# Softmax scaling moved from GpSimd's passes over the probabilities to VectorE on the value product

## The diff under test

GpSimd's multiplications of the probabilities are gone; TensorE transposes the plain exponentials, group by group, as soon as each group's four are done. VectorE spreads the reciprocal of each head's sum, times the gate, over 32 columns (rwide, 100 x 512), TensorE transposes that in four transposes into the bank p_pt[0], ScalarE copies it to rb (128 x 400), and VectorE multiplies the value product by rb in a pass of its own before it adds memt. The rounding of att to att_hi moves from VectorE to ScalarE, where it stands after twelve of the sixteen exponentials of the next item.

```diff
--- before.py
+++ after.py
@@ -823,8 +823,10 @@
         nmax = sb("nmax", [T, NH])
         sums = sb("sums", [T, NH])
         rsum = sb("rsum", [T, NH])
+        rwide = sb("rwide", [T, HG, HP, HD])
         pt = sb("pt", [T, NH, T])
         att = sb("att", [P, HG, T])
+        rb = sb("rb", [P, HG, T])
         att_hi, att_lo = sb("att_hi", [P, HG, T], F32R), sb("att_lo", [P, HG, T], F32R)
         x1 = sb("x1", [T, D])
         xres = sb("xres", [T, D])
...
...
@@ -988,14 +991,6 @@
                         nc.gpsimd.tensor_tensor(cn_lo[:, CV:CF, :], cn_raw[:, CV:CF, :], f32(cn_hi[:, CV:CF, :]), ALU.subtract)
                         nc.gpsimd.tensor_tensor(cn_lo[0:CR, CF, :], cn_raw[0:CR, CF, :], f32(cn_hi[0:CR, CF, :]),
                                                 ALU.subtract).then_inc(cnlop_ok, 1)
-                    b = i + 2
-                    if there(b):
-                        pool.wait_ge(rsum_ok, b + 1)
-                        for n in range(HG):
-                            h = slice(n * HP, (n + 1) * HP)
-                            nc.gpsimd.tensor_tensor(sc[:, h, :], sc[:, h, :],
-                                                    rsum[:, h].unsqueeze(2).to_broadcast([T, HP, T]),
-                                                    ALU.mult).then_inc(prob_ok, 1)
                     if final(i):
                         norm.centroid_power(pool)
                         norm.scale(pool, 0)
@@ -1006,11 +1001,17 @@
                         pool.wait_ge(var_ok, b + 1)
                         nc.gpsimd.tensor_tensor(rstd[:], rstd[:], npow[0:T, 0:1], ALU.pow).then_inc(rstd_ok, 1)
 
-                pool.wait_ge(ld_bo, DMA)
+                pool.wait_ge(ld_wo, 2 * DMA)
                 steps(pool, step)
 
             @block.scalar
             def _(act):
+                def att_split(b):
+                    act.wait_ge(sum_ok, b + 1)
+                    if after(b, 1):
+                        act.wait_ge(o_ok, b)
+                    nc.scalar.activation(att_hi[:], att[:], ACT.Copy).then_inc(ahi_ok, 1)
+
                 def step(i):
                     if final(i):
                         norm.centroid_squares(act)
@@ -1026,6 +1027,11 @@
                             act.wait_ge(pt_ok, HG * b + n + 1)
                             nc.scalar.activation(pt[:, n * HP:(n + 1) * HP, :].rearrange("k h q -> k (h q)"),
                                                  p_pt[n % 2][0:T, 0:HP * T], ACT.Copy).then_inc(ptev_ok, 1)
+                        act.wait_ge(rt_ok, b + 1)
+                        if after(b, 1):
+                            act.wait_ge(scaled_ok, b)
+                        nc.scalar.activation(rb[:].rearrange("p g t -> p (g t)"), p_pt[0][:, 0:HG * T],
+                                             ACT.Copy).then_inc(rtev_ok, 1)
                     b = i
                     if there(b):
                         act.wait_ge(xt_ok, b + 1)
@@ -1035,11 +1041,16 @@
                                              ACT.Copy).then_inc(xthi_ok, 1)
                     b = i + 2
                     if there(b):
-                        act.wait_ge(nmax_ok, b + 1)
+                        act.wait_ge(nmax_ok, 2 * (b + 1))
                         for h in range(NH):
+                            if h == NH - HG and there(b - 1):
+                                att_split(b - 1)
                             last = nc.scalar.activation(sc[:, h, :], sc[:, h, :], ACT.Exp, bias=nmax[:, h:h + 1],
                                                         scale=SCALE, accum_out=sums[:, h:h + 1])
-                        last.then_inc(exp_ok, 1)
+                            if h % HP == HP - 1:
+                                last.then_inc(exp_ok, 1)
+                    elif there(b - 1):
+                        att_split(b - 1)
                     b = i
                     if there(b):
                         act.wait_ge(x1_ok, b + 1)
...
@@ -1092,8 +1103,8 @@
                             nc.vector.tensor_tensor(sc[:, h, :].rearrange("q h k -> q (h k)"), p_s[n][0:T, 0:HP * T],
                                                     rel[:, h, :].rearrange("q h k -> q (h k)"), ALU.add).then_inc(add_ok, 1)
                         dve.wait_ge(add_ok, HG * (b + 1))
-                        nc.vector.tensor_reduce(nmax[:], sc[:], axis=AX_X, op=ALU.max).then_inc(max_ok, 1)
-                        dve.wait_ge(max_ok, b + 1)
+                        nc.vector.tensor_reduce(nmax[:], sc[:], axis=AX_X, op=ALU.max).then_inc(nmax_ok, 1)
+                        dve.wait_ge(nmax_ok, 2 * b + 1)
                         nc.vector.tensor_scalar(nmax[:], nmax[:], -SCALE, None, ALU.mult).then_inc(nmax_ok, 1)
                     b = i
                     if there(b):
@@ -1130,21 +1141,25 @@
                     b = i + 1
                     if there(b):
                         dve.wait_ge(pv_ok, b + 1)
+                        dve.wait_ge(rtev_ok, b + 1)
+                        nc.vector.tensor_tensor(att[:].rearrange("p g t -> p (g t)"), p_att[:, 0:HG * T],
+                                                rb[:].rearrange("p g t -> p (g t)"), ALU.mult).then_inc(scaled_ok, 1)
+                        dve.wait_ge(scaled_ok, b + 1)
                         dve.wait_ge(ld_mem, DMA * (b + 1))
-                        nc.vector.tensor_tensor(att[:].rearrange("p g t -> p (g t)"), p_att[:, 0:HG * T],
-                                                memt[:].rearrange("p g t -> p (g t)"), ALU.add).then_inc(sum_ok, 1)
-                        dve.wait_ge(sum_ok, b + 1)
+                        nc.vector.tensor_tensor(att[:], att[:], memt[:], ALU.add).then_inc(sum_ok, 1)
+                        dve.wait_ge(ahi_ok, b + 1)
                         if after(b, 1):
                             dve.wait_ge(o_ok, b)
-                        nc.vector.tensor_copy(att_hi[:], att[:]).then_inc(ahi_ok, 1)
-                        dve.wait_ge(ahi_ok, b + 1)
                         nc.vector.tensor_tensor(att_lo[:], att[:], f32(att_hi[:]), ALU.subtract).then_inc(alo_ok, 1)
                     b = i + 2
                     if there(b):
-                        dve.wait_ge(exp_ok, b + 1)
-                        nc.vector.reciprocal(rsum[:], sums[:]).then_inc(rec_ok, 1)
-                        dve.wait_ge(rec_ok, b + 1)
-                        nc.vector.tensor_scalar(rsum[:], rsum[:], gate[0:T, 2:3], None, ALU.mult).then_inc(rsum_ok, 1)
+                        dve.wait_ge(exp_ok, HG * (b + 1))
+                        if after(b, 1):
+                            dve.wait_ge(rt_ok, b)
+                        nc.vector.reciprocal(rsum[:], sums[:]).then_inc(rsum_ok, 1)
+                        dve.wait_ge(rsum_ok, 2 * b + 1)
+                        nc.vector.tensor_scalar(rwide[:], rsum[:].rearrange("q (o j) -> q o j", j=HP).unsqueeze(3).to_broadcast([T, HG, HP, HD]),
+                                                gate[0:T, 2:3], None, ALU.mult).then_inc(rsum_ok, 1)
                     b = i
                     if there(b):
                         dve.wait_ge(cnhi_ok, b + 1)
@@ -1209,15 +1224,25 @@
 
                 def softmax_t(b, part):
                     for n in part:
-                        pe.wait_ge(prob_ok, HG * b + n + 1)
+                        pe.wait_ge(exp_ok, HG * b + n + 1)
                         if n >= 2:
                             pe.wait_ge(ptev_ok, HG * b + n - 1)
+                        elif n == 0 and after(b, 1):
+                            pe.wait_ge(rtev_ok, b)
                         elif after(b, 1):
-                            pe.wait_ge(ptev_ok, HG * (b - 1) + n + 3)
+                            pe.wait_ge(ptev_ok, HG * b)
                         for j in range(HP):
                             last = nc.tensor.transpose(p_pt[n % 2][0:T, j * T:(j + 1) * T], sc[:, n * HP + j, :],
                                                        ident[0:T, 0:T])
                         last.then_inc(pt_ok, 1)
+
+                def sums_t(b):
+                    pe.wait_ge(rsum_ok, 2 * (b + 1))
+                    pe.wait_ge(ptev_ok, HG * b + 3)
+                    for o in range(HG):
+                        last = nc.tensor.transpose(p_pt[0][:, o * T:(o + 1) * T],
+                                                   rwide[:, o].rearrange("q j d -> q (j d)"), ident[0:T, 0:T])
+                    last.then_inc(rt_ok, 1)
 
                 def attention(b):
                     pe.wait_ge(ld_v, DMA * (b + 1))
@@ -1301,7 +1326,7 @@
                 def step(i):
 
                     for stage, b in ((scores, i + 2), (lambda b: softmax_t(b, range(2)), i + 1), (x1_t, i),
-                                     (lambda b: softmax_t(b, range(2, HG)), i + 1), (down, i - 1), (attention, i + 1), (up, i),
+                                     (lambda b: softmax_t(b, range(2, HG)), i + 1), (sums_t, i + 1), (down, i - 1), (attention, i + 1), (up, i),
```

(13 more changed lines are left out.)

## The computation

```python
scores = (q @ k.T + rel(q)) / sqrt(32)             # 16 heads, 100 x 100 each
attn = softmax(scores)
local_ctx = attn @ v                               # 100 x 32 for a head
combined = gate * local_ctx + (1 - gate) * global_attn
x = x + combined @ Wo.T + bo
ctx = ctx_1024                                     # 722 x 512 for an item
x = x + gelu(layernorm(x) @ ctx.T) @ ctx
```

## Where the time went without the edit

| | |
|---|---|
| time, median of 3 runs | 1867.83 us (1865.69 to 1879.41) |
| span of the profiled execution | 1871.6 us |
| PE (TensorE) busy | 1699.9 us, 91% |
| PEld (weight load) busy | 1495.1 us, 80% |
| DVE (VectorE) busy | 1157.3 us, 62% |
| ACT (ScalarE) busy | 799.3 us, 43% |
| POOL (GpSimd) busy | 582.8 us, 31% |

### Its profile

One profiled execution on the slowest core, in us unless ns is written; L12 is line 12 of the kernel. 1 busy time (PEld: TensorE's weight loads), 2 busy tenths in 40 slices (PEclk: granted clock), 3 DMA queues, 4 the chain that ended last, 5 costly groups with the idle time before them and its releaser, 6 DMA issues. The chain is left out here.

```text
span 1871.6 us, 29514 instructions
## 1 busy us (share of the span) xinstructions
PE 1699.9 (91%) x9672; PEld 1495.1 (80%) x9672; DVE 1157.3 (62%) x1910; ACT 799.3 (43%) x2079; POOL 582.8 (31%) x395
## 2 busy tenths in 40 slices
PE   3999999999878888888888888789999999999997
PEld 3989888999746666666666666579999999999997
DVE  7887875111168888898788888755444535444432
ACT  3334332111167777777677776344222222222211
POOL 3000001000067778886777777522000000000000
PEclk9999998555579899998898999889999999999999
DMA  4545533643467677777676776433001010110010
GB/s 133 140 127 160 149 111 124 180 144 131 149 199 225 216 244 229 236 227 236 214 238 216 226 238 204 129 106 109 27 28 53 24 32 27 28 53 23 14 36 27
DMA packets 182814, 253.22 MB, mean 135 GB/s; under 512 B 78979, under 2 KB 107779, under 8 KB 182351
## 3 DMA queue, kind: packets, MB, share of 16 engines
q1 hardware_dynamic: 182734, 252.17, 43.8%
HBM read 185.77 MB, written 64.72 MB: 134 GB/s over the span
## 5 line engine op out<-in xcount | busy, mean ns | idle before, releaser
L1608 DVE TENSOR_TENSOR arena<-arena,p_pg 128x400 f32<-128x400 f32 x128 | 73.0, 570 | 318.1 <-ACT arena L1508 315.3
L1508 ACT ACTIVATE arena<-p_ph,p_b_col 128x400 f32<-128x400 f32 x128 | 76.2, 595 | 389.1 <-PE p_ph L55 387.3
L996 POOL TENSOR_TENSOR p_sc<-p_sc,p_rsum 100x400 f32<-100x400 f32 x128 | 150.6, 1205 | 230.9 <-DVE p_rsum L1147 230.9
L1040 ACT ACTIVATE p_sc<-p_sc,p_nmax 100x100 f32<-100x100 f32 x512 | 185.9, 365 | 40.2 <-DVE p_nmax L1097 40.2
L793 PE MATMUL p_pr<-p_rel,p_q_bd 128*128 128x100 f32 x800 | 187.8, 439 | 2.3 <-PEq L320 2.3
L793 PEld LDWEIGHTS p_pr<-p_rel,p_q_bd 128*128 128x128 f32 x800 | 187.6, 331 | 2.7 <-issue 2.7
L53 PE MATMUL p_pout<-p_hg_hi,p_w_lo 128*128 128x400 f32 x512 | 183.2, 358 | 0.9 <-DVE p_hg_lo L1614 0.8
L53 PE MATMUL p_ph<-p_xnt_hi,p_w_lo 128*128 128x400 f32 x512 | 178.0, 348 | 0.0
L54 PE MATMUL p_ph<-p_xnt_lo,p_w_hi 128*128 128x400 f32 x512 | 177.2, 346 | 0.0
L55 PE MATMUL p_ph<-p_xnt_hi,p_w_hi 128*128 128x400 f32 x512 | 177.2, 346 | 0.0
L55 PE MATMUL p_pout<-p_hg_hi,p_w_hi 128*128 128x400 f32 x512 | 176.3, 344 | 0.0
(11 more groups left out here) (233 smaller groups left out, 4277.7 us busy)
## 6 DMA issues: line engine op xcount, KB each, us to landing
p_ct_raw<-in_ctx_t SPq DMA_DIRECT2D x32, 1444.0 KB, 7.0
p_cn_raw<-in_ctx_n SPq DMA_DIRECT2D x32, 1280.0 KB
rel_scratch<-p_rs SPq DMA_DIRECT2D x40, 500.0 KB, 2.6
p_rel<-rel_scratch SPq DMA_DIRECT2D x128, 156.2 KB
p_w_raw<-in_w SPq DMA_DIRECT2D x32, 256.0 KB, 2.7
p_xt<-in_x SPq DMA_DIRECT2D x8, 800.0 KB
q_scratch<-p_q SPq DMA_DIRECT2D x8, 800.0 KB, 3.7
k_scratch<-p_k SPq DMA_DIRECT2D x8, 800.0 KB, 6.9
```

Source lines behind the costliest of these rows:

```text
L996: nc.gpsimd.tensor_tensor(sc[:, h, :], sc[:, h, :], rsum[:, h].unsqueeze(2).to_broadcast([T, HP, T]), ALU.mult).then_inc(prob_ok, 1)
L1040: last = nc.scalar.activation(sc[:, h, :], sc[:, h, :], ACT.Exp, bias=nmax[:, h:h + 1], scale=SCALE, accum_out=sums[:, h:h + 1])
L1508: nc.scalar.activation(h[:, f % 2, :], p_h[f % 2][:, 0:GT], ACT.Gelu, bias=b1_col[:, f:f + 1]).then_inc(gelu_ok, 1)
L1608: nc.vector.tensor_tensor(h[:, f % 2, :], h[:, f % 2, :], p_g[:, 0:GT], ALU.mult).then_inc(mul_ok, 1)
```

## Expected

The mix stage, about 22 us for each of 32 items, was taken to bound, with TensorE's longest engine wait before the projection; -1 and +1.2 us per item netted about +0.1, 3 us in all, giving 1871 us, range 1830 to 1905.

## Measured

New time over old: 1.0143, so slower.

The changed kernel takes 1898.87 us (median of 4 runs, 1896.91 to 1901.08) against 1866.76 us for the kernel before, measured beside it (1859.29 to 1879.41). The ratio is 1.0143 with a 95% interval of 1.0097 to 1.0189 (the two medians alone give 1.0172, inside it), so it is slower by 1 to 2%. The profiled executions differ by 23.4 us (spans 1895.0 and 1871.6 us) at mean granted clocks of 0.920 and 0.914.

A forecast was written before the change was run, and what follows sets the result against it.

The forecast's parts named there:

- net +0.1 us an item: Mix stage: earlier normalisation up to -1 us against ScalarE's path and transposes up to +1.2 us; 3 us over 32 items.
- +1.2 us an item for TensorE's transposes and ScalarE's path: Mix stage: upper bound of the added cost per item from four transposes and ScalarE's later path.
- the outcome taken as likeliest, within 1%: Whole kernel: time within 1% of before, chance 0.42, against 0.30 faster and 0.28 slower by over 1%.
- The scaling on GpSimd lies beside the path: Mix stage: TensorE has no listed wait for GpSimd's four scaling passes, so removing their 4.8 us frees no path time.
- An earlier normalisation, up to -1 us an item: Mix stage: without scaling, the normalisation's small GpSimd steps come sooner, up to -1 us per item.
- The new addition is held by GpSimd's subtraction, and the projection gains nothing: VectorE's chain to the projection: addition ends 929.9 instead of 929.7, low part near 931.5 instead of 931.3; no gain.
- ScalarE stands 2.8 us in the middle of its exponentials and pays from time it had in hand: ScalarE after twelve exponentials: waits about 2.8 us for the sum; Gelu ends 3.4 us later, partly covered by slack.
- ScalarE's eviction fits into 0.7 us of slack: ScalarE ahead of the exponentials: the added eviction, about 0.5 us per item, uses 0.7 us of slack there.
- Four transposes on TensorE, 0.5 us: TensorE in the mix stage: four added transposes, about 0.5 us per item.
- The strongest way that the forecast named to the faster side: Addition precedes GpSimd's subtraction, projection starts 1.4 us sooner, time falls 45 us to 1825 us; faster by over 1%: 0.30.

## Afterwards

### Why the prediction was right about the range and missed two terms

The change made the kernel slower by 1.4% (1898.87 against 1866.76 us, interval of the ratio 1.0097 to 1.0189). The forecast was 1871 us with a range of 1830 to 1905 us and net +0.1 us an item. The range held because its upper end counts +1.2 us an item for TensorE's transposes and ScalarE's path with no gain against it, and that is near to what came; the sum itself was 28 us off, and the outcome taken as likeliest, within 1%, did not come. The main cause of the loss is four small transposes on TensorE, put ahead of the context product: with them and ScalarE's eviction behind them left out, and the rest of the change kept, the kernel took 1884.77 us, 14.1 us less; with the eviction alone left out it took 1901.08 us, no less. The second cause is one rounding at the filling of the pipeline, 6.1 us. A third part, in every item, was not isolated.

- **The scaling on GpSimd lies beside the path: right.** With the four passes left out of the kernel before and nothing put in their place, it took 1871.91 us, a ratio of 1.0014 (0.9993 to 1.0035). The 4.8 us an item were idle time's work.
- **An earlier normalisation, up to -1 us an item: missed, it was worth nothing.** The same run shows it: items 21.03 us apart against 20.97. At the full TensorE clock they were 0.15 us closer, but more time was spent at the lower clock level (75.1 against 64.9 us of the first 29 intervals). What GpSimd gained it spent waiting for VectorE's mean and variance, 6.5 us an item (194.8 us in 30).
- **The new addition is held by GpSimd's subtraction, and the projection gains nothing: right.** The addition took 2.29 us where, with GpSimd's subtractions moved behind it, it took 0.58 us. TensorE's pause ahead of the projection stayed at 2.8 us an item (58.2 us in 21 against 60.7 in 22). The VectorE instructions that were held read two SBUF operands or copied SBUF to SBUF, while VectorE's multiplication beside the addition, with one operand in PSUM, took 0.56 us over the start of the same subtraction. The Trainium skill, page "SBUF — State Buffer", section "Who interferes with whom", says that VectorE and GpSimd share one port pair, which it calls an exclusive lock, and that an instruction of VectorE with two SBUF inputs contends with a GpSimd one that reads SBUF. The trace agrees: the addition, begun 0.53 us after GpSimd's subtraction, ended 0.43 us after that did.
- **ScalarE stands 2.8 us in the middle of its exponentials and pays from time it had in hand: right in size, not shown to be free.** It stood 3.4 us (71.2 us in 21 items), and its later wait for TensorE's Gelu transposes fell from 57.4 us to 12.0 us in the same stretch. With the rounding back on VectorE the stand was gone and the kernel slower still (1914.67 us): VectorE's own chain then held addition, rounding and low part in a row, and items came 22.31 us apart. With GpSimd's subtractions moved behind the addition the stand was 2.0 us, and 0.18 us an item came back. But VectorE now waits for ScalarE where it did not before, 0.6 us an item for the rounding and 0.5 us for the last exponentials. Both waits stay when the transposes and the eviction are left out, and there items at the full clock are still 21.05 us apart against 20.2 to 20.5. No run shows whether these waits make that difference.
- **ScalarE's eviction fits into 0.7 us of slack: right.** Left out alone, it gave nothing back (1901.08 us). The wait for the row maxima that was this slack is gone from the list.
- **Four transposes on TensorE, 0.5 us, and with ScalarE's path at most +1.2 us that the normalisation would offset: this is the step that failed.** Their duration was right (0.53 us, with 0.29 us of waiting for ScalarE's third eviction ahead of them). What was not asked is who waits behind them. They stand before the context product, VectorE waits for that product to write x2, and VectorE's queue is in order. Against the kernel with the transposes and the eviction left out, x2, att and the low part of att all come 0.6 us later after the first exponential of the item (medians 1.52, 4.22 and 7.79 us without, 2.16, 4.82 and 8.39 with). In the kernel before this wait practically did not exist; after, it is 1.1 us an item, and without the transposes 0.2 us. Over the first 29 intervals items are 21.81 us apart, without transposes and eviction 21.33, and 21.07 in the kernel before: 0.5 of the 0.7 us an item is theirs. The last two intervals give 6.1 us back, so that over all 31 the items are 21.47 against 20.97 us apart, and +0.1 us became +0.5 us. The offset that should have paid for it was zero. That the place of the transposes costs this, and not their 0.5 us of work as such, is argued and not shown: TensorE's pause of 2.8 us ahead of the projection had room for them, but no run put them elsewhere.
- **The filling of the pipeline was left out of the sum.** In the middle of the stage ScalarE reaches the rounding of att before the sum is there. At the first item it is the other way round: the sum was there at 527.1 us and ScalarE, with twelve exponentials of the next item ahead of the rounding, rounded at 530.4. VectorE waited 3.9 us, the normalisation behind it came 1.3 us later than in the kernel before and then fell onto GpSimd's 2166-wide subtraction, which had started 0.07 us before it: an instruction of 0.55 us took 4.97 us. With this one rounding put ahead of the exponentials the kernel took 1892.79 us, 6.1 us less, the first item's copy of x1 came 6.2 us sooner, and the spacing stayed.

The two causes make 20.2 us (14.1 + 6.1). The loss is 32.1 us between the two medians and 26.7 us by the ratio (1.43% of 1866.76); in the profiled executions the two make 13.4 + 5.2 = 18.6 of 23.4 us. The remaining 5 to 12 us were not isolated by a run. They are larger still at the full clock, where items are 1.1 to 1.4 us further apart than before and the transposes and the eviction make 0.5 us of that; the kernel before spent more time at the lower clock level (64.9 against 41.0 us), and this covers a part. The strongest way that the forecast named to the faster side, the addition slipping in ahead of GpSimd (1825 us, below its own range), did not occur in the steady items; when it was made to occur by delaying GpSimd, the low part was held in its place and the kernel took 1888.70 us, still slower than before.

### What to carry to other kernels

Price a small instruction put into an in-order queue by who waits behind it: look for the first instruction of another engine that waits for the work it now precedes, and follow that engine's queue. When an instruction that stood held by a shared resource is moved away, ask which instruction takes its place in the wait. And price the first step of a software pipeline apart from the steady ones: an order that hides a wait in the middle can create one at the start.

### What the runs showed of the hardware

- A held VectorE instruction can take nine times its own time: the 100x512 normalisation took 4.97 us against 0.55 us in other items, ending 0.29 us after GpSimd's 2166-wide subtraction (539.32 + 4.75). GpSimd had started only 0.07 us before it.
- What happens between two GpSimd instructions looks like VectorE's turn. VectorE's held instruction ran on for 0.23 us past the end of the 1024-wide subtraction when it was the rounding, and for 0.43 us when it was the addition; the 512-wide subtraction behind it took 1.38 us in the first case and 1.60 us in the second, longer by about as much.
- What the lower clock level costs depends on how much TensorE waits. In the kernel before, an interval between items with 4.6 us at that level on average (64.9 us in 14) took 22.0 us against 20.2 us without. In the changed kernel one with 3.2 us (41.0 us in 13) took 22.1 us against 21.6. That the waits absorb the difference is argued from these figures and not shown.
